# One half of the list buffer used twice, and the turned tile's first half loaded ahead of the second half's stores

## The diff under test

The list of the second half is written into the first half of M, where the list of the first half was, after the first half's segments have been read; a fence (a drain of DVE) is put before it. The second list then doesn't need the second half of M, so the wait for that half's stores moves from before the second list to the end of the body. On SP, the loads of the turned tile's first half are issued ahead of the stores of its second half. The function `window`, on a path that few tiles take, is changed in the same way.

```diff
@@ SP, body
                     store_turned(G - 1, 0)
                     pieces(first_piece[n, b] + RING - places(n, b - 1)[3])
+                    load_turned(G - 1, 0)
                     store_turned(G - 1, 1)
-                    load_turned(G - 1, 0)
                     pieces(first_piece[n, b] + RING)
                     load_turned(G - 1, 1)
@@ DVE, list_below and segments
-                V.scalar_tensor_tensor(M[:, c], e[:, c], thr[p], e[:, c], ALU.is_le, ALU.mult,
+                V.scalar_tensor_tensor(M[:, 0:HALF], e[:, c], thr[p], e[:, c], ALU.is_le, ALU.mult,
                                        accum_out=below2 if half else below)
-            def segments(s0, s1):
-                for s in range(s0, s1):
+            def segments(half):
+                for s in range(SEGS // 2):
                     w = N // SEGS
-                    V.max(cand[:, 8 * s:8 * s + 8], M[:, s * w:(s + 1) * w])
+                    k = half * SEGS // 2 + s
+                    V.max(cand[:, 8 * k:8 * k + 8], M[:, s * w:(s + 1) * w])
@@ DVE, window
                 list_below(G, 0)
+                fence()
+                segments(0)
+                fence()
                 list_below(G, 1)
                 fence()
                 above(G)
-                segments(0, SEGS)
+                segments(1)
@@ DVE, body
                     list_below(G, 0)
                     fence()
-                    segments(0, SEGS // 2)
+                    segments(0)
...
                 if tile(b):
-                    if G > 0:
-                        v.wait_ge(m_stored[1], 64 * G)
+                    fence()
                     list_below(G, 1)
                     fence()
                     above(G)
-                    segments(SEGS // 2, SEGS)
+                    segments(1)
...
                     keep(G, ekeep, 0)
                     keep(G, ekeep, 1)
+                    if G > 0:
+                        v.wait_ge(m_stored[1], 64 * G)
                     v.wait_ge(flag_ready, G + 1)
```

## The computation

```python
def _top_p_attention(X, W1, W2, W3):
    q = X @ W1.T @ W2.T
    k = X @ W3.T
    logits = q @ k.T / TAU
    probs = jax.nn.softmax(logits, axis=-1)
    idx = jnp.argsort(-probs, axis=-1)
    sp = jnp.take_along_axis(probs, idx, axis=-1)
    cs = jnp.cumsum(sp, axis=-1)
    keep_sorted = cs - sp < TOP_P
    ...
    A = probs * mask
    return A / jnp.maximum(A.sum(-1, keepdims=True), 1e-12)
...
for n in range(STEPS):
    A = _top_p_attention(Xa, W1, W2, W3)
    Xf = R @ Xf
    Xa = A @ Xa
    Z = Z + Xf @ U1[n].T + Xa @ U2[n].T
h = X + Z
```

## Where the time went without the edit

| | |
|---|---|
| median of 3 runs | 2639.08 us (2627.49 to 2641.36) |
| profiled execution: its time, its span | 2632.61 us, 2630.8 us |
| PE busy | 2305.1 us, 88% |
| DVE busy | 2178.9 us, 83% |
| ScalarE (ACT) busy | 1813.3 us, 69% |
| GpSimd (POOL) busy | 1194.5 us, 45% |
| DMA moved | 474.85 MB, 180 GB/s on average |
| median from issue to landing: a store of the turned tile, a load | 4.1 us, 6.2 us |

### Its profile

How to read it: one execution, slowest core, us unless ns; L and a number is a source line. 1 busy time by engine, 2 the same in 40 slices (tenths; PEclk the granted TensorE clock), 3 DMA queues, 4 the chain that set the end, 5 groups by cost and what they waited for, 6 DMA issues and landing times.

```text
span 2630.8 us, 37178 instructions
## 1 busy us (share of the span) xinstructions
PE 2305.1 (88%) x10052; PEld 1939.6 (74%) x10052; DVE 2178.9 (83%) x5558; ACT 1813.3 (69%) x1265; POOL 1194.5 (45%) x2952
## 2 busy tenths in 40 slices
PE   6879999999999999999976999989599999999834
PEld 3458887888888888887765878868487788878734
DVE  6498888888988888888715999988899999988983
ACT  3677777777787777777129777768478777877630
POOL 0134444444444444445003565545455555665452
PEclk9989999999999999999988999989799999999977
DMA  4247777777777777876792777757377767776644
GB/s 155 74 125 184 192 186 204 211 187 188 193 205 201 186 193 192 212 206 175 191 293 87 194 201 209 202 143 191 104 197 209 204 177 196 192 194 182 173 107 104
DMA packets 710707, 474.85 MB, mean 180 GB/s; under 512 B 556256, under 2 KB 627488, under 8 KB 693984
## 3 DMA queue, kind: packets, MB, share of 16 engines
q1 hardware_dynamic: 710368, 471.43, 66.8%
HBM read 305.63 MB, written 165.68 MB: 179 GB/s over the span
## 4 chain that ended last, share of the span: by engine, by line
issue 36%; POOLq 17%; DVE 16%; PE 13%; SPq 5%; POOL 5%; DMA 4%; DVEq 4%
POOLq L492 17%; PE psA L661 9%; DMA AT<-t_s 4%; DVEq L834 4%; SPq L374 3%; DVE M L924 3%; DVE cand L931 3%; DVE E L1136 2%; DVE E L1008 2%; POOL thr L526 2%; PE psR L642 2%; DVE M L1125 2%; SPq L385 1%; PE psL L618 1%; PE psL L619 1%
## 5 line engine op out<-in xcount | busy, mean ns | idle before, releaser
L661 PE MATMUL psA<-XA,AT 128*128 128x256 f32 x4096 | 953.4, 393 | 183.0 <-DMA AT<-t_s 183.0
L661 PEld LDWEIGHTS psA<-XA,AT 128*128 128x128 f32 x4096 | 827.5, 203 | 294.6 <-DMA AT<-t_s 199.9
L642 PE MATMUL psR<-XB,adj 128*128 128x257 f32 (+1 forms) x4096 | 912.4, 380 | 0.0
L642 PEld LDWEIGHTS psR<-XB,adj 128*128 128x128 f32 x4096 | 778.2, 190 | 116.0 <-DMA adj<-adj_dram 0.3
L761 ACT ACTIVATE sink<-E,thr 128x4096 uint8<-128x4096 f32 x192 | 712.2, 3709 | 215.8 <-DVE thr L909 109.7
L768 ACT ACTIVATE sink<-E,thr 128x4096 uint8<-128x4096 f32 x192 | 712.3, 3710 | 15.0 <-issue 0.4
L1136 DVE TENSOR_SCALAR_CACHE_REDUCE E<-psL 128x1024 f32<-128x1024 f32 x256 | 309.1, 1220 | 115.4 <-PE psL L619 104.5
L931 DVE MAX8 cand<-M 128x8 f32<-128x256 f32 x1040 | 352.2, 411 | 4.9 <-issue 0.2
L806 ACT ACTIVATE E<-E,negmax 128x4096 f32<-128x4096 f32 x64 | 237.0, 3704 | 159.6 <-DVE negmax L1189 159.6
L924 DVE SCALAR_TENSOR_TENSOR M<-E,thr 128x2048 f32<-128x2048 f32 x130 | 305.5, 2351 | 28.4 <-POOL thr L530 23.1
L618 PE MATMUL psL<-K,qt 128*128 128x512 f32 x512 | 229.8, 449 | 91.1 <-DVE E L1136 69.9
(11 more groups left out here) (175 smaller groups left out, 1977.5 us busy)
## 6 DMA issues: line engine op xcount, KB each, us to landing
adj<-adj_dram SPq DMA_DIRECT2D x512, 256.0 KB, 8.6
t_s<-M SPq DMA_DIRECT2D x512, 256.0 KB, 4.1
AT<-t_s SPq DMA_DIRECT2D x512, 256.0 KB, 6.2
qt<-q_s SPq DMA_DIRECT2D x64, 128.0 KB, 9.5
XB<-x_dram SPq DMA_DIRECT2D x4, 1024.0 KB, 9.8
zf<-x_s SPq DMA_DIRECT2D x32, 128.0 KB, 9.6
y_s<-y_t SPq DMA_DIRECT2D x32, 128.0 KB, 9.6
z_s<-z_t SPq DMA_DIRECT2D x32, 128.0 KB, 1.9
```

Source lines behind the costliest of these rows:

```text
L642: last = nc.tensor.matmul(psR[:, 0:w], adj[:, j % RING, k * P:(k + 1) * P], XB[:, jt, 0:w], start=False, stop=(jt == NT - 1))
L661: last = nc.tensor.matmul(psA[:, 0:D], lhs[:, h, j // 2, j % 2], XA[:, jt, 0:D], start=(jt == 0), stop=(jt == NT - 1))
```

## On the chip

Change in run time: -1.4%.

The changed kernel takes 2601.49 us (median of 4 runs, 2596.50 to 2611.28), the kernel before 2639.03 us (4 runs, 2627.49 to 2641.36). The ratio is 0.9864, 95% interval 0.9828 to 0.9899: 37.5 us less. Its profiled execution took 2611.28 us, with a span of 2609.5 us, the slowest of the four.

The account below looks back on a forecast made before the run. PE was taken to set the first step's pace and DVE the second's: gains of 30 and 12 us, less 5 for the fence, net about 37, taken as 33, giving 2606 us, range 2583 to 2637.

Parts of the forecast that it names:

- Where the loads stood in the way: SP's issue order in the turned tile: first-half loads wait behind the second stores and could start about 3 us earlier.
- Which engine had to have the time: PE sets the first step's pace, gain 30 us; DVE the second's, with 23 us to win, 12 counted.
- the 30 us: First step's gain, counted from PE's 53.5 us of waits for the turned tile's loads, mostly on the path.
- The fence: Added fence on DVE: about 0.15 us in each of 64 tiles, 10 us in all, half on the path: 5.
- later pieces and small loads: Adjacency pieces and small loads are also issued later, so the net gain of 37 us is taken as 33.
- The second half: Its stores start about 3.5 us later, its loads some 6 us later, landing near 1927; no large wait expected there.
- The way to the other side: Second-half loads come too late for PE: 1 us wait in each of 64 tiles plus fences, near 2660 us.
- The rival: On the DMA queues: the gain comes from transfers queueing less; spread transfers in old order would take 2600 to 2615 us.

## Afterwards

### Why the prediction was right

The main cause of the 37.5 us (2639.03 to 2601.49) is that the turned tile's first half is back in AT sooner, because its four loads are no longer issued behind the four stores of the second half. With the shared half of the list kept and only the order on SP put back, the kernel took 1.0043 of the time before; with the order, 0.9864. The order is worth 47 us (uncertain by some 12), and the fence that goes with sharing the half of M takes about 11 of them back.

**Where the loads stood in the way.** The prediction read from SP's timeline that the first half's loads waited behind 4.8 us of stores, and could start about 3 us earlier. Measured over 56 tiles (the first and the last of the first step, the last three of the second and three with bodies of over 44 us are left out), the loads start 8.9 us after the turn begins instead of 12.3 in the first step and 12.6 in the second, and PE starts the first product 2.3 us earlier in the first step and 3.7 us earlier in the second (medians from the turn: 21.0 to 18.8 and 20.7 to 17.0). Since the load then comes before PE is free, PE's own work starts the product. This was right.

**Which engine had to have the time.** The prediction gave the first step 30 us and the second 12, since PE set the pace in the first, while DVE, with 23 us of waits that could be won, set it in the second. With the new order in the first step only, its share came to 32 us; in the second step only, 12 us, each uncertain by 8 to 9 us. PE waited 113.7 us for loads in the second step and 53.5 us in the first (45.8 of the 113.7 are two waits at the last tiles, which hardly changed), yet the second gained less than half as much: DVE's 18.4 us of waits for the product were what it could win, its 4.7 us for stores stayed, and PE waits for DVE instead now. The wait that is longest on a page isn't the one that is worth most. The choice of the engine was right, and both sizes came out.

**What the 30 us were made of.** Here the number was in part lucky. The prediction took them from PE's waits for the loads alone, but in the traces of the first step these waits fell by less: from 53.5 to 37.0 us with the whole change. In the two kernels whose times give the 32 us, the one with the half shared and the old order and the one with the new order in the first step only, they were 57.7 and 34.2 us, 23.5 us less. The rest lies in a cost that it had no term for: PE's granted clock sometimes fell when PE took up work after a wait. One product of the kernel before, which took 8.87 us where the tile's second, without a wait, took 7.07 us:

```profile
333.15 8.87 PE L661 MATMUL psA<-XA,AT 128*128 128x256 f32 x32 [3.25 <-DMA AT<-t_s]
```

The granted clock in the two halves of that product (columns: stretch, us, busy us and instructions of PE, granted clock, DMA share, GB/s):

```profile
333.20:337.60 4.40, 4.40 (x13) 0.61 1.07 241
337.60:342.00 4.40, 4.40 (x22) 1.00 1.01 332
```

The first half ran partly at 1.2 GHz and partly at 2.4 GHz (0.61 on average), the second all at 2.4 GHz, and the product took 8.87 us instead of 7.07. Of the 56 tiles, 43 waited before their first product and 18 of these products took over 8 us; after the change none did, and 7 of the second products did, of 39 that waited. None that had not waited was so long. Over the whole trace, the product's matmuls of the kernel before, of the changed kernel, and then of those two kernels:

```profile
L661 PE MATMUL psA<-XA,AT 128*128 128x256 f32 x4096 | 953.4, 393 | 183.0 <-DMA AT<-t_s 183.0
L661 PE MATMUL psA<-XA,AT 128*128 128x256 f32 x4096 | 936.5, 388 | 133.6 <-DMA AT<-t_s 133.0
```

```profile
L661 PE MATMUL psA<-XA,AT 128*128 128x256 f32 x4096 | 960.0, 395 | 192.5 <-DMA AT<-t_s 192.4
L664 PE MATMUL psA<-XA,AT 128*128 128x256 f32 x4096 | 947.9, 391 | 172.3 <-DMA AT<-t_s 172.1
```

So 12.1 us of PE's own time went with the 23.5 us of waits, 36 us together, beside 32 us in the measured times. That is an estimate from one trace of each kernel; no run sets the clock apart from the waits.

**The fence.** It was priced at 0.15 us in each of 64 tiles, 10 us, and only half of that was put on the path. The fence alone, added to the kernel before, made it 0.57% slower (0.35% to 0.80%), 15 us; the shared half with its fence cost 0.43% (0.17% to 0.70%), 11 us; and the gap ahead of the second list grew by 0.17 us, 11 us in 64 tiles. This was the term that was mis-sized, 5 us for 11 to 15. Whether the step in which PE sets the pace hid its part is open: from the first tile's turn to the last's the first step took 1136.9 us before, 1138.6 with the fence alone and 1144.0 with the half shared, the second 1145.1, 1155.0 and 1157.4, in one trace of each. That the sum came out all the same is luck: the mis-sizing was made up for by taking the sum of 37 us down to 33 for later pieces and small loads, and by an order worth 47 us where 42 were counted.

**The second half.** "I expect no large wait there" said of the second half's loads did not hold. In the 56 tiles, 43 waited for the first half's loads before, 110 us in all; after, none does, and 39 wait for the second half's loads, 65 us in all, 1.7 us each. Those loads start about 20.1 us after the turn instead of 15.5 to 16.0, because their stores are issued behind the first half's loads and SP then stands until those stores have landed. That is less than the 6 us that the prediction gave, but PE is through with the first half sooner too. The prediction read this from one tile, and that tile has indeed no such wait after the change. So about 60% of PE's wait for loads in these tiles came back at the second half. That is the new limit of this order, and why PE's waits of the first step fell by 16.5 us and not by all of the 53.5.

**The way to the other side.** The prediction feared 1 us in each tile at the second half and 2660 us. The wait came (39 tiles with 1.7 us), but it took the place of a longer one (43 tiles with 2.6 us). What would really have made it slower is something else: with the order changed and the list left in both halves of M, the kernel took 1.0498 of the time before, 131 us more, because the second list stood for the later stores (108.7 and 92.7 us in the two steps' traces). The sharing of the half is what makes the order affordable.

**The rival.** The times from issue to landing fell with the change, 8.6 to 5.9 us for an adjacency piece and 6.2 to 4.9 us for a turned load, so less queueing might have been the cause rather than the earlier issue. With a wait of SP between the two sets of stores, but stores before loads, the kernel was 1.5% slower than before and the landing times stayed at 8.6 and 6.3 us, so this way of spreading gains nothing. The shorter landings go with the new order, and how much of the 47 us they make, beside the earlier issue, wasn't separated.

### What to carry to other kernels

When one engine issues all transfers in program order, look at each transfer that another engine waits for, and ask what is issued ahead of it that nobody waits for yet; then ask which buffer holds that other transfer back, and free it first. Price the gain of each stage by the waits of the engine that sets its pace, not by the longest wait on the page. Look also at how long the work took that came right after each wait, for a wait of PE can cost more than itself. Count a fence on DVE in full, once for each pass, until a run shows that some of it is hidden.

### What the runs showed of the hardware

A fence on DVE ahead of a long instruction opened a gap of 0.17 us each time, and 64 of them in a kernel of some 2640 us cost 11 us (4 to 18) in one kernel and 15 us (9 to 21) in another, so by the medians none of it was hidden behind waits.

After a wait PE's granted clock fell in some tiles and not in others. In the kernel before, 18 of the 43 first products that had waited took over 8 us, mostly 8.87; they had waited 1.8 to 4.4 us. The other 25 took at most 7.2 us, like those without a wait, and one of them had waited 3.5 us.

The time from issue to landing of the same transfers depended on what was issued around them: a 256 KB adjacency piece took 8.6 us (median) with both halves' loads issued almost back to back, and 5.9 us with them 11 us apart. Its bytes and their number were the same. A set of four stores took SP 3.29 us to issue when it came first, and 6.29 us right behind four loads, in the tile shown of the changed kernel.
